# Splitting LSTM weights with one scale for all experts, and a tanh scale from a register, in a ViT block with LSTM experts

## The chip, the cores and the metric

The kernel runs on one core of a Trainium2 chip. The metric is the device time of one execution in microseconds (us). Before the change it was 702.33 us (median of 3 runs, 701.96 to 702.87).

## What is computed

The input is 128 images of 3x64x64. Each is cut into 16 patches of 768 values and embedded to 128 channels. Then come an attention block with two band masks (window 9 and 17, 8 heads of 16 channels) and a mixture of 8 experts, each of which is an LSTM over the 128 images (the batch of the LSTM is the 16 patches):

```python
h = tok(x)                                    # 2048 tokens x 128
h = h + attn(layernorm(h), qkv_w, proj_w, proj_b)
h = h + ffn(layernorm(h), router_w, router_b, Wi, Wh, b, Wo, bo)

def _expert(x_seq, Wi, Wh, b, Wo, bo):        # one of 8, for both choices of the top-2 routing
    def step(carry, xt):
        h, c = carry
        gates = xt @ Wi + h @ Wh + b
        i_, f_, g_, o_ = jnp.split(gates, 4, axis=-1)
        c = sigmoid(f_) * c + sigmoid(i_) * tanh(g_)
        h = sigmoid(o_) * tanh(c)
        return ((h, c), h @ Wo + bo)
```

Tokens that an expert wasn't chosen for enter it as zeros, and its outputs are weighted by the softmax of the two top logits.

## The kernel before

**Setup.** The 2048 tokens are four pieces of 512; two of them (streams z = 0 and 1) are worked on side by side, in two rounds (`attention(0)`, `attention(1)`, both unrolled). Per round and stream: embedding matmuls L264, bias by ScalarE L475, transposes L256, copies L465, layernorm on VectorE (statistics L670, a chain of operations on 128x8 elements for both streams at once, normalising L651), q, k and v (L291 to L294), two half-selections of k by ScalarE (L468), scores L307, masks, maxima and subtraction on VectorE (L719 to L722), Exp on ScalarE L510, sums L728, transposes L738, the product with v L331, a selection of the heads on VectorE (L752 and L756: four and four operations of 128x128), projection L338, second layernorm, router matmuls L348. Each engine has its own queue, and everything in a queue runs in the order in which it is written; semaphores join the queues. `warm_up` (L271) issues matmuls whose result nobody reads.

**Expert weights.** `w32` holds W_in and W_hid of the 8 experts in float32 (128 x 8 x 1024). SyncE loads them with the bias row `base` after the second patches (L180 to L186). GpSimd subtracts `base` from W_in (L923, eight operations of 128x512), SyncE then loads the gate bias (L186), GpSimd doubles the cell gate (L930). VectorE takes the largest absolute value per row and expert (`weights_top`, L595, eight reductions of 128x1024, spread over three places of the two rounds), makes powers of two of them (`weights_power`, round 1), GpSimd reduces those across partitions (L936), writes the inverse scales (L940 to L946), multiplies the weights (L950, eight of 128x1024), ScalarE rounds them to float16 (`weights_high`, L484), and GpSimd writes the float16 remainder (L954). Then `w_ready` lets TensorE and ScalarE begin the loop.

**Routing.** After round 1 VectorE finds the two top experts of all tokens (L791 to L812), TensorE transposes masks and weights (L359), ScalarE copies them (L543, L544), and they go to DRAM and come back broadcast to all partitions (L207, L191, L195).

**The loop.** 128 steps of the LSTM: 8 unrolled, 14 x 8 in a hardware loop, 8 unrolled. All 8 experts and both choices run at once, in two groups g of four experts, half a step apart. Gates come from six matmul passes of four (L375 from the inputs, L388 from the hidden state; float16 high and low parts). ScalarE applies tanh to the gates i, f, g (128x384) and to gate o (128x128), both at L549, with the inverse of the weights' scale as a pointer to one value per partition (`unscale[:, g:g+1]`). VectorE forms the products L830 and the cell state L837; TensorE transposes gate o (L396) and the cell state (L398); ScalarE takes its tanh (L554, an immediate scale of 0.5); VectorE forms the hidden state as float16 high and low parts (L847, L854, L859) and masks the input of the step after next (L868). GpSimd weights the state for the output (L971, L976). TensorE's output matmuls (L417, L419) of the 8 steps before lie in all steps but the first 8.

## Time and profile before

| | before |
|---|---|
| median of 3 runs | 702.33 us |
| profiled execution | 700.48 us |
| its span | 698.7 us |
| setup, up to the first gate matmul | 175.9 us |
| PE busy | 626.9 us (90%) |
| DVE busy | 524.0 us (75%) |
| ACT busy | 336.8 us (48%) |
| POOL busy | 274.8 us (39%) |

PE is TensorE's matmul side and PEld its weight loads, DVE is VectorE, ACT ScalarE, POOL GpSimd, SP SyncE. Rows of the profile name an engine, a line of the kernel, the operation, what it writes and reads, and how long it was busy. Since one engine works for the next, idle time in a row's brackets, and what ended it, tells more than busy shares. A row "x4" merges four operations of one line; its time runs from the first start to the last end.

### The profile page before, as it was taken

The page shows a single profiled execution, that of the slowest core. Times are in us where ns is not written, and L with a number is a line of the kernel's source. Part 1 is how long each engine was busy: PE and PEld are TensorE (multiplying, and loading weights), DVE is VectorE, ACT ScalarE, POOL GpSimd, SP SyncE. Part 2 cuts the span into 40 slices and gives each one's busy share as a digit, 9 for nine tenths or more (in the row PEclk, how much of TensorE's full clock was granted, in tenths as well). Part 3 has the DMA queues.
Part 4 walks back from the last instruction along what each step waited for, and adds up shares of the span by engine and source line. Part 5 has one row for each costly group of instructions (what it writes and reads, how often), then busy time and mean ns, then how long its engine had stood idle before and what let it go on. Part 6 is the DMA issues. An engine that isn't in the chain of part 4 may idle for free.

```text
span 698.7 us, 22139 instructions
## 1 busy us (share of the span) xinstructions
PE 626.9 (90%) x8262; PEld 292.4 (42%) x8262; DVE 524.0 (75%) x1710; ACT 336.8 (48%) x858; POOL 274.8 (39%) x570
## 2 busy tenths in 40 slices
PE   6866780556999999999999999999999999999997
PEld 2433550334334444444444444444444444444443
DVE  0579884884687877877787778777787777777875
ACT  1222233403455555555555555555555555555553
POOL 1074007960243343444343444343443443443443
PEclk9987686665999999999999999999999999999999
DMA  8950000000311121111111111122211121111120
GB/s 280 347 174 2 1 1 2 2 1 17 72 47 46 49 62 53 48 49 51 51 58 51 45 49 45 49 61 56 49 45 52 49 58 51 49 45 49 46 63 12
DMA packets 34190, 40.78 MB, mean 58 GB/s; under 512 B 7256, under 2 KB 19816, under 8 KB 34160
## 3 DMA queue, kind: packets, MB, share of 16 engines
q1 hardware_dynamic: 34160, 40.37, 19.0%
q8 instruction: 20, 0.33, 0.2%
q14 instruction: 10, 0.08, 0.0%
HBM read 39.12 MB, written 1.25 MB: 58 GB/s over the span
## 4 chain that ended last, share of the span: by engine, by line
PE 80%; DVE 11%; issue 3%; ACT 2%; POOL 2%; DMA 1%; SPq 0%; DVEq 0%; POOLq 0%
PE quad L388 27%; PE quad L375 26%; PE quad L396 9%; PE quad L398 5%; PE quad L419 5%; DVE mix L646 2%; PE quad L264 2%; DVE st L646 1%; DVE work L646 1%; PE quad L331 1%; PE quad L417 1%; PE quad L348 1%; POOL w L950 1%; DVE bn L670 1%; DMA work<-in_patches_dram 1%
## 5 line engine op out<-in xcount | busy, mean ns | idle before, releaser
L549 ACT ACTIVATE work<-quad,unscale 128x384 f32<-128x384 f32 (+1 forms) x512 | 228.3, 471 | 78.7 <-PE quad L388 76.7
L388 PE MATMUL quad<-w,h 128*32 128x512 f16 x3072 | 241.1, 382 | 0.1
L971 POOL TENSOR_TENSOR hc<-work 128x128 f32<-128x128 f32 x256 | 125.4, 490 | 289.2 <-DVE h L859 200.8
L375 PE MATMUL quad<-w,xm 128*32 128x512 f16 x3072 | 233.6, 381 | 1.0 <-DVE xm L868 1.0
L830 DVE SCALAR_TENSOR_TENSOR work<-work 128x256 f32<-128x256 f32 x256 | 114.6, 448 | 51.0 <-ACT work L549 51.0
L554 ACT ACTIVATE work<-quad 128x128 f32<-128x128 f32 x256 | 71.1, 278 | 152.4 <-PE quad L398 145.7
L388 PEld LDWEIGHTS quad<-w,h 128*32 128x32 f16 x3072 | 70.7, 94 | 124.7 <-DVE h L847 49.3
L976 POOL TENSOR_TENSOR mix<-hc 128x64 f32 (+1 forms) x256 | 82.9, 324 | 44.9 <-POOL hc L971 43.6
L859 DVE TENSOR_TENSOR h<-work,h 128x128 f16<-128x128 f32 x256 | 75.7, 296 | 26.7
L375 PEld LDWEIGHTS quad<-w,xm 128*32 128x32 f16 x3072 | 67.4, 95 | 62.1 <-DVE xm L868 24.1
L847 DVE SCALAR_TENSOR_TENSOR h<-quad,work 128x128 f16<-128x128 f32 x256 | 73.0, 285 | 25.5 <-ACT work L554 15.2
L396 PE MATMUL quad<-cst,work 128*128 128x128 f32 x256 | 84.2, 329 | 0.5 <-ACT work L549 0.5
L398 PE MATMUL quad<-cst,work 128*128 128x128 f32 x256 | 76.1, 297 | 0.1
L837 DVE SCALAR_TENSOR_TENSOR work<-work 128x128 f32<-128x128 f32 x256 | 72.6, 283 | 4.4
L396 PEld LDWEIGHTS quad<-cst,work 128*128 128x128 f32 x256 | 35.5, 139 | 96.2 <-ACT work L549 53.7
L854 DVE SCALAR_TENSOR_TENSOR work<-quad,work 128x128 f32<-128x128 f32 x256 | 71.4, 279 | 0.0
L868 DVE TENSOR_TENSOR xm<-xT,work 127x512 f16<-127x512 f16 x128 | 53.7, 420 | 6.7 <-DMA work<-scr_m 6.7
L419 PE MATMUL quad<-mix,wo 128*128 (+1 forms) x256 | 49.9, 291 | 1.1 <-POOL mix L976 1.1
L271 PE MATMUL quad<-tokw 128*128 128x512 f32 x54 | 30.1, 704 | 18.5 <-ACT work L510 18.5
L398 PEld LDWEIGHTS quad<-cst,work 128*128 128x128 f32 x256 | 36.0, 140 | 5.3 <-DVE work L837 0.6
L419 PEld LDWEIGHTS quad<-mix,wo 128*128 128x128 f32 x256 | 36.8, 190 | 3.2 <-POOL mix L976 1.3
L923 POOL TENSOR_TENSOR w<-w,mix 128x512 f32<-128x512 f32 x8 | 12.6, 1606 | 35.0 <-DMA mix<-in_w_in_dram 35.0
(142 smaller groups left out, 401.6 us busy)
## 6 DMA issues: line engine op xcount, KB each, us to landing
work<-scr_c SPq DMA_DIRECT2D x64, 256.0 KB, 3.1
work<-scr_m SPq DMA_DIRECT2D x64, 128.0 KB, 2.9
work<-in_patches_dram SPq DMA_DIRECT2D x4, 768.0 KB, 5.6
mix<-in_patches_dram SPq DMA_DIRECT2D x4, 768.0 KB, 6.9
w<-in_w_in_dram SPq DMA_DIRECT2D x1, 2048.0 KB, 12.0
mix<-in_w_in_dram SPq DMA_DIRECT2D x1, 2048.0 KB, 18.0
w<-in_w_hid_dram SPq DMA_DIRECT2D x1, 2048.0 KB, 22.1
out_dram<-h SPq DMA_DIRECT2D x16, 64.0 KB, 2.5
```

The lines of the kernel that those rows point to most:

```text
L375: pe.matmul(gates(g, par)[32 * q:32 * q + 32], xm[:, par, part, 32 * e:32 * e + 32], w16[:, e, w, :], start=n == 0, stop=False)
L388: m = pe.matmul(gates(g, par)[32 * q:32 * q + 32], h16[:, 1 - par, part, 32 * e:32 * e + 32], w16[:, e, w, :], start=False, stop=n == 2)
L396: pe.transpose(turned[g][:, 0:P], gt[:, g, 3 * P:4 * P], ident)
L398: pe.transpose(turned[g][:, P:2 * P], gt[:, g, 4 * P:5 * P], ident).then_inc(pair["tr_ready"][g], 1)
L419: m = pe.matmul(yT_bank, wo[:, n - 1, :], mix[:, n - 1, tokens], start=False, stop=n == EXPERTS)
L549: act.activation(gt[:, g, gates], gate_bank[g][par][:, gates], ACT.Tanh, scale=unscale[:, g:g + 1]).then_inc(pair[ready][g], 1)
L830: dve.scalar_tensor_tensor(out=prod[:, g, :].rearrange("p (a u) -> p a u", u=P), in0=gt[:, g, 0:2 * P].rearrange("p (a u) -> p a u", u=P), ...
L837: dve.scalar_tensor_tensor(out=gt[:, g, 4 * P:5 * P], in0=prod[:, g, P:], scalar=0.5, in1=prod[:, g, 0:P], op0=ALU.mult, op1=ALU.add).then ...
L847: dve.scalar_tensor_tensor(out=h16[:, par, 0, cols(g)], in0=turned[g][:, 0:P], scalar=1.0, in1=thc[:, g, :], op0=ALU.add, op1=ALU.mult).th ...
L859: dve.tensor_tensor(h16[:, par, 1, cols(g)], hs[:, par, cols(g)], h16[:, par, 0, cols(g)], ALU.subtract).then_inc(pair["low_ready"][g], 1)
L971: pool.tensor_tensor(hc[:, cols], hs[:, par, cols], cst_s[:, half, in_half * SEQ + g * HALF:in_half * SEQ + (g + 1) * HALF], ALU.mult).the ...
L976: pool.tensor_tensor(mix[:, 4 * g:4 * g + 4, bass.ds(s * PATCHES, PATCHES)], by_choice[:, :, 0, :], by_choice[:, :, 1, :], ALU.add).then_i ...
```

## The change

One scale serves all experts. It comes from a bound: each row's sum of absolute values (over both matrices) instead of its maximum, times 2^-10; `W_TOP` falls from 1024 to 16. ScalarE makes the sums in round 0 (`weights_sum`, Abs with an accumulator), GpSimd reduces the 8 columns across partitions, VectorE makes the power of two (`weights_power`, now at the end of round 0). ScalarE scales and rounds in one operation (`weights_high`, now Identity with a pointer scale, six experts early in round 1 and two later); VectorE writes the remainder (`weights_low`, three places). GpSimd's multiplication and subtraction, its 8 small copies and `w_ready` are gone. The first half of the heads' selection goes from four VectorE operations to one ScalarE operation per stream, and the second half keeps its four. SyncE issues the loads of the expert weights ahead of the second patches. The gates' tanh takes its scale from a register of ScalarE, which is loaded once before the loop. The diff, cut to its core (declarations and names left out):

```diff
@@ constants @@
-W_TOP = 1024.0
+W_TOP = 16.0
+SUM_SCALE = 2.0 ** -10
...
+        def head_parts(z):
+
+            heads = quads[z][:, :, 0:256].rearrange("p j (t h q) -> p h j t q", t=ROW_TILES, h=2)
+            return ([heads[:, h] for h in range(2)],
+                    B[z]["oT"].rearrange("p (t j q) -> p j t q", t=ROW_TILES, j=4))
 
...
@@ -174,12 +180,12 @@
+            sp.dma_start(w32[:, :, 0, :], w_in.rearrange("e p n -> p e n")).then_inc(S["w_in_in"], 16)
+            sp.dma_start(base, w_in[:, BIAS_ROW, :].partition_broadcast(P)).then_inc(S["w_in_in"], 16)
+            sp.dma_start(w32[:, :, 1, :], w_hid.rearrange("e p n -> p e n")).then_inc(S["w_hid_in"], 16)
             for z in range(STREAMS):
...
                 load_patches(z, 1)
-            sp.dma_start(w32[:, :, 0, :], w_in.rearrange("e p n -> p e n")).then_inc(S["w_in_in"], 16)
-            sp.dma_start(base, w_in[:, BIAS_ROW, :].partition_broadcast(P)).then_inc(S["w_in_in"], 16)
-            sp.dma_start(w32[:, :, 1, :], w_hid.rearrange("e p n -> p e n")).then_inc(S["w_hid_in"], 16)
             sp.dma_start(wo[:, :, :], w_out.rearrange("e p n -> p e n")).then_inc(S["w_out_in"], 16)
@@ -397,8 +403,12 @@
-            pe.wait_ge(S["w_ready"], 1)
+            pe.wait_ge(S["ones_ready"], 4 + 1)
+            pe.wait_ge(S["high_ready"], EXPERTS)
+            pe.wait_ge(S["w_low"], EXPERTS)
             pe.wait_ge(S["zeroed"], 1)
+            for g in range(2):
+                pe.wait_ge(pair["mixed"][g], 1)
             for z in range(STREAMS):
@@ -478,15 +488,24 @@
+            def weights_sum():
+                act.wait_ge(S["cell_ready"], EXPERTS)
+                for e in range(EXPERTS):
+                    act.activation(w16[:, e, 0:2, :], w32[:, e, :, :], ACT.Abs, scale=SUM_SCALE,
+                                   accum_out=sums[:, 0, e:e + 1]).then_inc(S["sum_ready"], 1)
             def weights_high(first, count):
+                act.wait_ge(S["scale_ready"], 1)
                 for e in range(first, first + count):
-                    act.wait_ge(S["scaled"], e + 1)
-                    act.activation(w16[:, e, 0::2, :], w32[:, e, :, :], ACT.Copy
+                    act.activation(w16[:, e, 0::2, :], w32[:, e, :, :], ACT.Identity, scale=scale
                                    ).then_inc(S["high_ready"], 1)
...
                     copy(z, i, "h1_tr", B[z]["h1_f"], 1, "h1_ready")
+                if last:
+                    weights_high(0, 6)
                 for z in range(STREAMS):
@@ -502,16 +521,12 @@
                     ins.then_inc(pair["split_ready"][z], 1)
-                if last:
-                    weights_high(0, 2)
                 for w in range(2):
...
                         embedding(0, i + 1)
-                    if last:
-                        weights_high(2 + 2 * w, 2)
                 for z in range(STREAMS):
@@ -520,10 +535,16 @@
                     ins.then_inc(pair["ax_ready"][z], 1)
+                if not last:
+                    embedding(1, i + 1)
+                for z in range(STREAMS):
+                    heads, own = head_parts(z)
+                    act.wait_ge(pair["heads_ready"][z], i + 1)
+                    own_head(z, own, heads[0], 4).then_inc(pair["half_ready"][z], 1)
                 if last:
                     weights_high(6, 2)
-                if not last:
-                    embedding(1, i + 1)
+                else:
+                    weights_sum()
                 for z in range(STREAMS):
@@ -543,10 +564,12 @@
+            unscaled = act.alloc_register("unscaled")
             def gate_tanh(g, s, par, gates, ready):
...
                     act.wait_ge(pair["gates_ready"][g], s + 1)
-                act.activation(gt[:, g, gates], gate_bank[g][par][:, gates], ACT.Tanh, scale=unscale[:, g:g + 1]
+                act.activation(gt[:, g, gates], gate_bank[g][par][:, gates], ACT.Tanh, scale=unscaled
                                ).then_inc(pair[ready][g], 1)
@@ -555,7 +578,8 @@
             IFG, O = slice(0, 3 * P), slice(3 * P, 4 * P)
-            act.wait_ge(S["w_ready"], 1)
+            act.wait_ge(S["power_done"], 5)
+            act.reg_load(unscaled, unscale.bitcast(I32)[0:1, :])
             gate_tanh(0, 0, 0, IFG, "ifg_ready")
@@ -584,30 +608,35 @@
         def _(dve):
-            LINKS = 86
+            LINKS = 78
             dve.wait_ge(S["const_in"], 16)
...
-            def weights_top(first, count):
-                dve.wait_ge(S["cell_ready"], EXPERTS)
+            def weights_power():
+                dve.wait_ge(S["sums_ready"], 1)
+                top, power, inverse = (scl[:, n:n + 1] for n in range(3))
+                dve.tensor_reduce(top, sums[:, 1, :], AX_X, ALU.max).then_inc(S["power_done"], 1)
+                dve.wait_ge(S["power_done"], 1)
+                dve.tensor_scalar(top, top, TINY, None, ALU.max).then_inc(S["power_done"], 1)
+                dve.wait_ge(S["power_done"], 2)
+                dve.tensor_scalar(power.bitcast(I32), top.bitcast(I32), EXPONENT, None,
+                                  ALU.bitwise_and).then_inc(S["power_done"], 1)
+                dve.wait_ge(S["power_done"], 3)
+                dve.tensor_scalar(inverse.bitcast(I32), power.bitcast(I32), -1.0, TWICE_BIAS,
+                                  ALU.mult, ALU.add).then_inc(S["power_done"], 1)
+                dve.tensor_scalar(unscale, power, 0.25 / W_TOP, None, ALU.mult).then_inc(S["power_done"], 1)
+                dve.wait_ge(S["power_done"], 4)
+                dve.tensor_scalar(scale, inverse, W_TOP, None, ALU.mult).then_inc(S["scale_ready"], 1)
+            def weights_low(first, count):
                 for e in range(first, first + count):
-                    dve.tensor_reduce(tops[:, e:e + 1], w32[:, e, :, :].rearrange("p a n -> p (a n)"), AX_X, ALU.max,
-                                      apply_absolute_value=True).then_inc(S["tops_ready"], 1)
-            def weights_power():
-                dve.wait_ge(S["tops_ready"], EXPERTS)
-                power, minus_inverse, inverse = (scl[:, n, :] for n in (0, 1, 5))
-                dve.tensor_scalar(tops[:, :], tops[:, :], TINY, None, ALU.max).then_inc(S["top_done"], 1)
-                dve.wait_ge(S["top_done"], 1)
-                dve.tensor_scalar(power.bitcast(I32), tops[:, :].bitcast(I32), EXPONENT, None,
-                                  ALU.bitwise_and).then_inc(S["top_done"], 1)
-                dve.wait_ge(S["top_done"], 2)
-                dve.tensor_scalar(inverse.bitcast(I32), power.bitcast(I32), -1.0, TWICE_BIAS,
-                                  ALU.mult, ALU.add).then_inc(S["top_done"], 1)
-                dve.wait_ge(S["top_done"], 3)
-                dve.tensor_scalar(minus_inverse, inverse, -1.0, None, ALU.mult).then_inc(S["power_ready"], 1)
+                    dve.wait_ge(S["scale_ready"], 1)
+                    dve.wait_ge(S["high_ready"], e + 1)
+                    dve.scalar_tensor_tensor(out=w16[:, e, 1::2, :], in0=w32[:, e, :, :], scalar=scale,
+                                             in1=w16[:, e, 0::2, :], op0=ALU.mult, op1=ALU.subtract
+                                             ).then_inc(S["w_low"], 1)
@@ -707,8 +736,7 @@
                 if last:
-                    weights_top(6, 2)
-                    weights_power()
+                    weights_low(0, 3)
                 for z in range(STREAMS):
@@ -737,29 +765,19 @@
-                if not last:
-                    weights_top(0, 3)
-                def parts(z, j):
-                    return (quads[z][:, j, 0:256].rearrange("p (t h q) -> p t h q", t=4, h=2),
-                            B[z]["oT"].rearrange("p (t j q) -> p t j q", t=4, j=4)[:, :, j, :])
-                for z in range(STREAMS):
-                    dve.wait_ge(pair["heads_ready"][z], i + 1)
+                if last:
+                    weights_low(3, 1)
+                for z in range(STREAMS):
+                    heads, own = head_parts(z)
+                    dve.wait_ge(pair["half_ready"][z], i + 1)
                     for j in range(4):
-                        heads, own = parts(z, j)
-                        count[0] += 1
-                        ts(own, heads[:, :, 0, :], own_col(4), None, ALU.mult).then_inc(S["dve_done"], 1)
-                    for j in range(4):
-                        heads, own = parts(z, j)
-                        dve.wait_ge(S["dve_done"], i * LINKS + (count[0] - 3 + j))
-                        ins = stt(own, heads[:, :, 1, :], own_col(5), own, ALU.mult, ALU.add)
+                        ins = stt(own[:, j], heads[1][:, j], own_col(5), own[:, j], ALU.mult, ALU.add)
                     ins.then_inc(pair["oT_ready"][z], 1)
...
                 if not last:
-                    weights_top(3, 3)
+                    weights_power()
                 for_all = lambda z: slice((i * STREAMS + z) * SUPER, (i * STREAMS + z + 1) * SUPER)
@@ -812,6 +830,7 @@
             dve.sem_inc(S["ck_ready"])
+            weights_low(4, 4)
@@ -932,32 +951,9 @@
-            pool.wait_ge(S["power_ready"], 1)
-            pool.partition_all_reduce(scl[:, 2:4, :].rearrange("p a e -> p (a e)"),
-                                      scl[:, 0:2, :].rearrange("p a e -> p (a e)"), P, bass.bass_isa.ReduceOp.max
-            pool.tensor_scalar(scl[:, 4, :], scl[:, 3, :], -W_TOP, None, ALU.mult).then_inc(S["scale_ready"], 1)
-            pool.tensor_scalar(unscale8[:, :], scl[:, 2, :], 0.25 / W_TOP, None, ALU.mult).then_inc(S["prep_done"], 1)
-            for e in range(EXPERTS):
-                pool.tensor_copy(unscale[q, e // 4:e // 4 + 1], unscale8[q, e:e + 1]).then_inc(S["ones_ready"], 1)
-            for e in range(EXPERTS):
-                pool.tensor_scalar(w32[:, e, :, :], w32[:, e, :, :], scl[:, 4, e:e + 1], None, ALU.mult
-            for e in range(EXPERTS):
-                pool.wait_ge(S["high_ready"], e + 1)
-                pool.tensor_tensor(w16[:, e, 1::2, :], w32[:, e, :, :], w16[:, e, 0::2, :], ALU.subtract
-            pool.sem_inc(S["w_ready"])
...
+            pool.wait_ge(S["sum_ready"], EXPERTS)
+            pool.partition_all_reduce(sums[:, 1, :], sums[:, 0, :], P, bass.bass_isa.ReduceOp.max
+                                      ).then_inc(S["sums_ready"], 1)
```

## Rows read from the trace of the kernel before

**Rows 1.** TensorE's timeline, loop: start, us, engine, line, operation [idle <-releaser]

```profile
416.19 0.33 PE L396 MATMUL quad<-cst,work 128*128 128x128 f32 x1
416.37 0.33 PE L398 MATMUL quad<-cst,work 128*128 128x128 f32 x1
...
417.86 0.33 PE L396 MATMUL quad<-cst,work 128*128 128x128 f32 x1
418.03 0.27 PE L398 MATMUL quad<-cst,work 128*128 128x128 f32 x1
...
420.13 0.33 PE L396 MATMUL quad<-cst,work 128*128 128x128 f32 x1
```

**Rows 2.** Timeline of VectorE in the loop, the cell state of group 0

```profile
416.03 0.29 DVE L837 SCALAR_TENSOR_TENSOR work<-work 128x128 f32<-128x128 f32 x1
```

**Rows 3.** Timeline of ScalarE in the setup, round 1

```profile
107.43 1.27 ACT L468 ACTIVATE mix<-quad,cst 128x512 f32<-128x512 f32 x2 [1.97 <-PE quad L307]
115.01 1.06 ACT L484 ACTIVATE w<-w 128x1024 f16<-128x1024 f32 x1 [6.31 <-POOL w L950]
...
128.48 1.99 ACT L484 ACTIVATE w<-w 128x1024 f16<-128x1024 f32 x2
```

**Rows 4.** VectorE's timeline in the setup

```profile
24.81 1.11 DVE L651 TENSOR_SCALAR work<-work,st 128x128 f32<-128x128 f32 x4
...
38.70 1.63 DVE L646 TENSOR_TENSOR work<-work,cst 128x512 f32<-128x512 f32 x1
...
78.18 0.34 DVE L646 TENSOR_TENSOR st<-bn 128x8 f32<-128x8 f32 x3
...
88.78 0.87 DVE L670 BATCH_NORM_STATS2 bn<-work 128x6 f32<-128x128 f32 x4 [0.39 <-ACT work L465]
...
119.52 0.69 DVE L728 TENSOR_REDUCE st<-work 128x32 f32<-128x512 f32 x1 [7.86 <-ACT work L510]
...
126.44 1.47 DVE L646 TENSOR_TENSOR mix<-mix,st 128x512 f32<-128x512 f32 x1
...
146.41 5.71 DVE L646 TENSOR_TENSOR st<-bn 128x8 f32<-128x8 f32 x3
...
175.29 0.76 DVE L868 TENSOR_TENSOR xm<-xT,work 127x512 f16<-127x512 f16 x2 [6.74 <-DMA work<-scr_m]
```

**Rows 5.** Timeline of GpSimd in the setup

```profile
38.04 12.57 POOL L923 TENSOR_TENSOR w<-w,mix 128x512 f32<-128x512 f32 x8 [34.96 <-DMA mix<-in_w_in_dram]
...
100.38 0.40 POOL L936 PARTITION_ALL_REDUCE scl<-scl  x1 [39.70 <-DVE scl L610]
107.61 0.27 POOL L940 TENSOR_SCALAR scl<-scl 128x8 f32<-128x8 f32 x1 [6.83 <-issue]
...
135.22 16.71 POOL L954 TENSOR_TENSOR w<-w 128x1024 f16<-128x1024 f32 x8
```

**Rows 6.** TensorE's timeline in the setup, transposes

```profile
82.62 0.66 PE L256 MATMUL quad<-cst,work 128*128 128x128 f32 x4 [2.04 <-DVE work L651]
...
156.23 1.12 PE L256 MATMUL quad<-cst,work 128*128 128x128 f32 x4 [7.40 <-DVE work L651]
```

**Rows 7.** Windows of the start; last column: GB/s by DMA

```profile
0.00:12.00 12.00, 5.49 (x10) 2.54 (x11) 0.00 (x0) 0.00 (x0) 2.54 (x14) 1.00 0.83 291
15.00:42.00 27.00, 19.31 (x274) 11.18 (x273) 14.44 (x44) 7.21 (x12) 3.96 (x3) 0.90 0.99 348
```

**Rows 8.** Groups by form, 213:698 us: busy us, mean ns | idle before

```profile
L549 ACT ACTIVATE work<-quad,unscale 128x128 f32<-128x128 f32 x238 | 86.0, 361 | 0.0
...
L976 POOL TENSOR_TENSOR mix<-hc 128x64 f32 x224 | 72.2, 322 | 40.7 <-POOL hc L971 40.7
...
L554 ACT ACTIVATE work<-quad 128x128 f32<-128x128 f32 x239 | 66.4, 278 | 144.4 <-PE quad L398 137.8
...
L976 POOL TENSOR_TENSOR mix<-hc 128x64 f32<-128x64 f32 x16 | 5.6, 348 | 1.3
```

**Rows 9.** Line L976: duration min/median/max, ns (POOLq: GpSimd's sequencer)

```profile
L976 POOLq FUSED_REGOPS  x240: 46/46/46, 182.0 to 662.7; - x120
```

24 lines of the change are left out of this document (5 added, 19 removed).

## The prediction

> **What bounds the kernel now.** I read the page first: the chain that ended last is mostly TensorE's, so I split the run where the recurrent loop begins (about 176 us) and read the two parts apart.
>
> *The loop (176 to 697 us, 128 steps).* The timeline of TensorE shows that it is issued without rest, so what counts is by how much two starts lie further apart than the same two instructions elsewhere. In a step that also carries output work, the transposes L396 and L398 of group 0 start 0.18 us apart, the same pair of group 1 0.17 us; the period is 3.94 us [rows 1]. VectorE's cell product L837 of group 0 ends at 416.32, 0.05 before L398 starts [rows 1, 2]: that transpose waits for the cell state by 0.01 to 0.02 us, about 0.015. The next cell state descends from the tanh of gates i, f, g of group 0, which ScalarE starts when TensorE finishes the gates. So this tanh stands in a closed ring of no slack: if it gets slower, each step gets longer by all of it; if it gets faster, a step gains 0.015 us and then TensorE's own order is the bound.
>
> *The setup (0 to 176 us).* Here VectorE, ScalarE and TensorE hand work to each other, and GpSimd's weight work stands between them in two places. First, ScalarE's Exp of the second round is queued behind `weights_high(0, 2)`, which waits for GpSimd: it idles 6.31 us [rows 3], and VectorE, done with its last score subtraction at 111.66, idles 7.86 us before L728 [rows 4]. Second, GpSimd's eight subtractions L954 run from 135.22 to 151.93 [rows 5]; three VectorE operations on 128x8 elements take 5.71 us in that time, the same three 0.34 us in round 0 [rows 4]. One GpSimd subtraction there takes 2.09 us (16.71/8), so each of the three waited for about one of them. After the setup the routing comes back from DRAM: VectorE idles 6.74 us before the first masked input at 175.29 [rows 4].
>
> **The change part by part**, against the profiled execution (700.48 us, of which 698.7 span; the median of the runs is 1.85 above it, and I take the difference as it is to the median).
>
> 1. *Maxima, scale and split leave GpSimd.* The wait of 6.31 us goes. What is late next is nothing but the Exp itself, since its input is there at 111.66: the L728 that started at 119.52 starts at about 111.6, as L728 follows the subtraction in round 0. -7.9 us.
> 2. *The softmax of round 1 without GpSimd.* One of its subtractions took 1.47 instead of 0.69 us [rows 4] and three more took 0.2 to 0.45 us too long in the same way: -1.8, of which 0.2 comes back as the second Exp is then the later one. -1.6.
> 3. *The layernorm after it.* 5.71 becomes 0.34: -5.4.
> 4. *TensorE's clock behind that hole.* Four transposes took 1.12 us at 156.23 after an idle 7.40 us, and 0.66 us at 82.62 after 2.04 us [rows 6]. With the hole gone the second round looks like the first, from the transposes to the last router matmul: 4.5 instead of 5.4 us. -0.8; bounds 0 and -1.5.
> 5. *Half of the heads' selection goes to ScalarE* (an ACTIVATE of 128x512 with a pointer scale, 0.69 us: a pair takes 1.27 [rows 3]) in the place of four VectorE operations (1.04 us). Only stream 1 is on the path, once in each round: -0.3 each.
> 6. *Loads of the expert weights ahead of the second patches.* The base rows now are 8.1 MB into the queue. By 12 us 3.5 MB have moved, and from 15 to 42 us the rate is 348 GB/s [rows 7], so with up to 0.7 MB of lag in the queue they land at 25 to 27 us instead of 38.0 [rows 5]. GpSimd's subtraction L923 then runs from about 26 to 38.5, where VectorE has the normalising L651 (from 24.81 [rows 4]), two additions with 3.6 us of idle time behind them and copies from PSUM. What it slowed before were the score additions (38.70: 1.63 instead of 0.69 us [rows 4]; four such in all, 3.2 us, but stream 1's alone on the path). I take -1.8 in round 0; bounds -2.6 and 0. The patches still land by 36 and 41 us, before the embeddings of round 1 begin (42.9 and 55 us). SyncE's queue: the gate bias goes out once L923 is done, some 12 us earlier than now.
> 7. *The new chain of the bound, in round 0.* ScalarE has the second half-selection done at about 71.0 (1.8 earlier than the heads allow now). Eight Abs with an accumulator follow. No row shows an accumulator: below, the pitch of a 128x1024 ACTIVATE, 0.93 us (two in 1.99, one 1.06 [rows 3]); above, that plus one small instruction of 0.27; I take 1.06, nearer the row that has the same shape. It ends at 79.6. Then the reduction across partitions, 0.14 + 7.2 us until its successor runs [rows 5] (half as many columns; I take no gain). VectorE now waits for this in `weights_power`, and behind it are queued the two xT subtractions, the logits and the first statistics of round 1; who waits for those is all of round 1. 87.0 + 1.1 (five dependent small operations) + 1.6 = 89.7, against 88.78 now [rows 4]. With pitch 0.93 it is 88.6, with 1.2 90.8; where term 6 gives nothing, 1.8 more, where it gives 2.6, 0.8 less. From here on the setup is later by +0.9, bounds -1.0 and +3.8. This includes term 6 and the 0.3 of round 0. ScalarE's two h2 copies, queued behind the eight Abs, end at 80.9 and the next transpose is due at 81.2: covered, and 0.8 late at the upper pitch.
> 8. *The rest of the split.* `weights_high(0, 6)` on ScalarE is 6 x 0.93 = 5.6 us from 89.6, where ScalarE now idles 6.1 us in wait for the normalised rows: nothing. `weights_low(0, 3)` on VectorE, each at most twice the 0.69 us of a 128x512 operation, replaces 3.1 us of maxima: nothing, as the copies of stream 1 behind it idle 0.44 us. One more sits in front of the half-selection, 1.1 us, covered by TensorE's work on stream 1. `weights_low(4, 4)` is 4.6 us from 167.4 and delays the zeroing to 172.8, covered by the idle time up to 175.29 [rows 4] with 2.5 us left. Without that cover it would cost 4.6. ScalarE's register load waits only for itself, between 172.6 and 178: nothing.
> 9. *The tanh with a scale from a register.* The 128x128 tanh with a pointer takes 361 ns, the one with an immediate 278 ns [rows 8]: a register could save 0.083 us of latency. What a register operand costs, no ScalarE row shows. The nearest is GpSimd's L976, whose address comes from a register in the loop and is fixed in the last body: idle 40.7/224 = 0.18 us before it, against 1.3/16 = 0.08 [rows 8], so 0.10, of which 0.046 is register arithmetic [rows 9] that a loaded value doesn't need. I take a cost of 0.055, nearest that row; bounds 0 and 0.10. Net -0.03 per tanh, so the 0.015 of the ring goes in 120 steps, and about 0.03 in the first 8, which carry no output: -2.0. With the cost at 0.10: +0.02 x 120 = +2.4. With none: still -2.2, by the ring.
>
> The Trainium skill (ScalarE: Activation LUTs, What ACT_TABLE_LOAD costs) puts each pointer operand at about 93 ns; the rows' 83 ns agree. Taken per step along the ring, it would make 128 x 0.093 = 11.9 us; the ring's own slack says 2.0.
>
> Sum: +0.9 - 7.9 - 1.6 - 0.3 - 5.4 - 0.8 - 2.0 = -17.1 us. 702.33 - 17.1 = 685.2.
>
> **The rivals.**
> - *A: the loop gains the tanh in full.* If TensorE's order is looser than the starts say, 128 x 0.083 = 10.6 replaces 2.0: 676.6. For it: the first 8 steps do wait on this way. Against: in the other 120 the pair of starts is within 0.015 us of the pair that does not wait [rows 1].
> - *B: GpSimd's train meets the first layernorm.* If the base rows land at 24 us or before, which takes a queue that runs some 10% faster from 12 us on than the mean, VectorE's small operations with two inputs each wait for a subtraction of 1.57 us (12.57/8 [rows 5]), as three did at 146.41. Three to five of them: +5, so 690. For it: the chain ends at 24.8, close to the landing. The Trainium skill (SBUF — State Buffer, Who interferes with whom) says that tensor_scalar in a 2-port mode also takes the pair shared with GpSimd. By that the eight L651 would be blocked as well, those of stream 1 with 2.8 us of slack: as a mechanism here, four waits of 1.2 us less the slack, +2, 687.2. No row has an L651 beside GpSimd.
> - *C: a dear register.* At a cost of 0.10 to 0.20 us the ring grows by 0.02 to 0.12 us: 689.6 to 701.6.
> - *D, the other side: slower than before.* The same mechanism at its place, between the end of the gates' matmuls and the start of the tanh in ScalarE's sequencer. The setup's 15.1 us are eaten from 15.1/120 = 0.126 net, a cost of 0.21 per tanh; at 0.25 it is 702.3 - 15.1 + 20 = 707.2. Against: the GpSimd row is at 0.10 with its arithmetic.
> - *E: Abs needs another table*, two loads of 1.28 us and a drain in round 0: +2.5, 687.7. The profile has one load in all for Identity, Copy, Exp and Tanh. I count it within the forecast's range.
> - *F: the change doesn't relieve the Exp*, because the reduction is so late that `weights_high(0, 6)` blocks the copies behind it. It has 6 us of slack over what term 7 needs; I count it with C's tail.
>
> **How the numbers follow.** Forecast 0.64 (its own range 682 to 689), A 0.06, B 0.09, C 0.14, D 0.05, F 0.02. The range runs from 680.5 (term 7 at its lower end, term 4 at -1.5, and the 4.4 us in which TensorE has no instructions at 36.8 down to the 1.7 of round 1) to 692.0 (B, or C up to a cost of 0.12). A, most of C and D lie outside, 0.2. Within 0.2% is about what a measurement of this kernel can tell from no change: 700.9 to 703.7. Faster 0.92, same 0.02, slower 0.06.
>
> **What would show it.** In the changed profile: no idle time over 1 us on VectorE before the first L728-like reduction of round 1; three statistics additions at 0.34 us in both rounds; the first statistics of round 1 at 88.6 to 90.7, behind an idle time of VectorE that the all-reduce ends; a period of 3.93 us in the loop's steps with output (3.94 now); the tanh of 128x128 near 280 ns; GpSimd's first subtraction at 25 to 27 us. I am wrong if the loop's period moves by more than 0.03 us either way, or if the round-1 statistics start after 93 us.

## The result, and the profile after

| | before | after |
|---|---|---|
| median | 702.34 us (4 runs, 701.96 to 702.87) | 679.75 us (4 runs, 678.28 to 681.21) |
| profiled execution, its span | 700.48, 698.7 us | 679.73, 677.9 us |
| first gate matmul | 175.87 us | 160.69 us |
| first and last row of outputs (L417, after: L427) | 210.58, 691.93 us | 195.80, 670.20 us |
| last row of outputs to the end of the span | 6.8 us | 7.7 us |

After/before is 0.9678 (95% interval 0.9656 to 0.97): 22.6 us faster. The forecast was 685.2 with a range from 680.5 to 692.0, so the time fell out of the range by 0.75 us, below it. By the table the two spans part by 15.2 us up to the first gates, get back 0.4 in the first eight steps, part by 6.95 more over the 120 steps between the two rows of outputs, and get back 0.9 in the tail: 20.8 us.

VectorE's timeline of the kernel after, in the setup (the lines answer to rows 4; L756 is the old L728, L699 the old L670, L675 the old L646, L887 the old L868, L680 the old L651, L619 the first line of `weights_power`):

```profile
25.35 4.11 DVE L680 TENSOR_SCALAR work<-work,st 128x128 f32<-128x128 f32 x4
29.38 4.97 DVE L680 TENSOR_SCALAR mix<-mix,st 128x128 f32<-128x128 f32 x4
...
51.49 0.68 DVE L756 TENSOR_REDUCE st<-work 128x32 f32<-128x512 f32 x1
...
83.04 1.11 DVE L680 TENSOR_SCALAR mix<-mix,st 128x128 f32<-128x128 f32 x4
84.06 0.15 DVE L619 TENSOR_REDUCE scl<-sums 128x1 f32<-128x8 f32 x1
...
89.16 0.87 DVE L699 BATCH_NORM_STATS2 bn<-work 128x6 f32<-128x128 f32 x4 [1.31 <-ACT work L475]
...
112.32 0.68 DVE L756 TENSOR_REDUCE st<-work 128x32 f32<-128x512 f32 x1
...
124.70 1.25 DVE L766 STREAM_TRANSPOSE work<-work 128x1024 f32<-128x1024 f32 x1 [0.87 <-ACT work L478]
...
135.69 0.87 DVE L699 BATCH_NORM_STATS2 bn<-mix 128x6 f32<-128x128 f32 x4
136.59 0.34 DVE L675 TENSOR_TENSOR st<-bn 128x8 f32<-128x8 f32 x3
...
152.48 4.87 DVE L637 SCALAR_TENSOR_TENSOR w<-w,scl 128x1024 f16<-128x1024 f32 x4 [0.22 <-DVE work L830]
157.41 0.48 DVE L838 MEMSET work<- 128x512 f32 x1
...
160.11 0.76 DVE L887 TENSOR_TENSOR xm<-xT,work 127x512 f16<-127x512 f16 x2 [1.94 <-DMA work<-scr_m]
```

Both holes of round 1 are gone: the L756 of 112.32 follows the subtraction before it with no idle time, and the three additions take 0.34 us at 136.59 where they took 5.71 [rows 4]. New is the start: the eight normalising operations L680 of round 0 take 4.11 and 4.97 us instead of 1.11 and 1.11. And L619, the operation that had to wait for the new all-reduce, starts right behind the work ahead of it.

GpSimd's timeline in the same kernel (answers to rows 5) says with whom L680 shares its time, and when the reduction runs:

```profile
25.67 9.82 POOL L942 TENSOR_TENSOR w<-w,mix 128x512 f32<-128x512 f32 x8 [22.59 <-DMA mix<-in_w_in_dram]
...
82.14 0.47 POOL L955 PARTITION_ALL_REDUCE sums<-sums  x1 [33.05 <-ACT w L495]
```

ScalarE's timeline, first and last of the eight sums, then the six high parts in round 1:

```profile
73.60 1.05 ACT L495 ACTIVATE w<-w 128x1024 f16<-128x1024 f32 x1
74.54 0.19 ACT L495 ACTIVATION_READ_ACCUMULATOR w<-w 128x1 f32 x1
...
80.87 1.04 ACT L495 ACTIVATE w<-w 128x1024 f16<-128x1024 f32 x1
...
89.88 6.33 ACT L501 ACTIVATE w<-w,scl 128x1024 f16<-128x1024 f32 x6
```

The eight sums take 8.3 us, 1.04 each. TensorE's timeline in the loop (answers to rows 1; L402 and L404 are the transposes, L429 the output matmul):

```profile
402.31 0.33 PE L402 MATMUL quad<-cst,work 128*128 128x128 f32 x1
402.48 0.28 PE L404 MATMUL quad<-cst,work 128*128 128x128 f32 x1
402.59 0.41 PE L429 MATMUL quad<-mix,wo 128*128 x2
...
406.19 0.33 PE L402 MATMUL quad<-cst,work 128*128 128x128 f32 x1
```

A step is 3.88 us, before 3.94 [rows 1]. The period moved by 0.06 us, which is one of the two signs by which the prediction said that it would be wrong (more than 0.03 us). ScalarE's groups by form for the tanh (answers to rows 8):

```profile
L572 ACT ACTIVATE work<-quad 128x384 f32<-128x384 f32 x256 | 125.8, 491 | 102.6 <-PE quad L394 102.6
L572 ACT ACTIVATE work<-quad 128x128 f32<-128x128 f32 x256 | 69.6, 272 | 0.0
```

### The profile page after: what moved, and what is told of

It reads as the page before. It is cut to its first block, busy times and chain, and to the rows that moved or that the text cites. A ratio compares the mean times of both kernels' runs of the same rounds, so it can differ in the third digit from the quotient of the medians.

```text
span 677.9 us, 22153 instructions
## 1 busy us (share of the span) xinstructions
PE 618.1 (91%) x8262; PEld 288.3 (43%) x8262; DVE 514.2 (76%) x1696; ACT 301.9 (45%) x878; POOL 228.7 (34%) x544
## 4 chain that ended last, share of the span: by engine, by line
PE 83%; DVE 10%; issue 3%; ACT 2%; DMA 2%; POOL 0%; SPq 0%; DVEq 0%; POOLq 0%
PE quad L394 27%; PE quad L381 26%; PE quad L402 10%; PE quad L429 5%; PE quad L404 4%; PE quad L270 2%; PE quad L277 1%; DVE mix L675 1%; DVE work L680 1%; PE quad L337 1%; DVE work L675 1%; DVE mix L680 1%; PE quad L427 1%; PE quad L344 1%; DVE bn L699 1%
## 5 line engine op out<-in xcount | busy, mean ns | idle before, releaser
L967 POOL TENSOR_TENSOR hc<-work 128x128 f32<-128x128 f32 x256 | 125.0, 488 | 336.7 <-issue 176.2
L572 ACT ACTIVATE work<-quad 128x384 f32<-128x384 f32 (+1 forms) x512 | 182.1, 382 | 102.6 <-PE quad L394 102.6
L849 DVE SCALAR_TENSOR_TENSOR work<-work 128x256 f32<-128x256 f32 x256 | 117.3, 458 | 46.9 <-ACT work L572 46.8
L402 PE MATMUL quad<-cst,work 128*128 128x128 f32 x256 | 84.2, 329 | 0.4 <-ACT work L572 0.4
L402 PEld LDWEIGHTS quad<-cst,work 128*128 128x128 f32 x256 | 35.6, 139 | 96.0 <-issue 95.4
L404 PE MATMUL quad<-cst,work 128*128 128x128 f32 x256 | 70.6, 276 | 0.1
L887 DVE TENSOR_TENSOR xm<-xT,work 127x512 f16<-127x512 f16 x128 | 54.1, 423 | 1.9 <-DMA work<-scr_m 1.9
L429 PE MATMUL quad<-mix,wo 128*128 (+1 forms) x256 | 51.1, 296 | 0.8 <-POOL mix L972 0.8
L429 PEld LDWEIGHTS quad<-mix,wo 128*128 128x128 f32 x256 | 37.4, 193 | 3.0 <-POOL mix L972 1.0
L404 PEld LDWEIGHTS quad<-cst,work 128*128 128x128 f32 x256 | 35.8, 140 | 0.7 <-DVE work L856 0.7
L277 PEld LDWEIGHTS quad<-tokw 128*128 128x128 f32 x54 | 12.2, 240 | 22.9 <-issue 22.9
## 6 DMA issues: line engine op xcount, KB each, us to landing
mix<-in_patches_dram SPq DMA_DIRECT2D x4, 768.0 KB, 10.6
```

The costliest lines, as they stand in the source:

```text
L402: pe.transpose(turned[g][:, 0:P], gt[:, g, 3 * P:4 * P], ident)
L404: pe.transpose(turned[g][:, P:2 * P], gt[:, g, 4 * P:5 * P], ident).then_inc(pair["tr_ready"][g], 1)
L429: m = pe.matmul(yT_bank, wo[:, n - 1, :], mix[:, n - 1, tokens], start=False, stop=n == EXPERTS)
L572: act.activation(gt[:, g, gates], gate_bank[g][par][:, gates], ACT.Tanh, scale=unscaled).then_inc(pair[ready][g], 1)
L849: dve.scalar_tensor_tensor(out=prod[:, g, :].rearrange("p (a u) -> p a u", u=P), in0=gt[:, g, 0:2 * P].rearrange("p (a u) -> p a u", u=P), ...
L967: pool.tensor_tensor(hc[:, cols], hs[:, par, cols], cst_s[:, half, in_half * SEQ + g * HALF:in_half * SEQ + (g + 1) * HALF], ALU.mult).the ...
```

## The experiments

Three questions: what the loop gained and by which instruction (e1 to e4); how the two holes of the setup hang together (e9); what the early loads, the reduction and the heads' selection did (e5 to e8, e10, e11), where two of my terms missed.

### Which tanh makes the loop shorter

**e1_pointer**: all tanh take the scale from the column in SBUF again.

```diff
-ACT.Tanh, scale=unscaled
+ACT.Tanh, scale=unscale
```

> The changed kernel with the gates' tanh taking its scale from the pointer again, all else as changed. Theory R (a ring through the tanh of group 0's gates i, f, g binds a step, and the register shortens it): a body of 8 steps goes back from 31.80 to 32.27 us, the first 8 steps lose about 1, in all 686 to 687.5 us. Rival (what the loop gained came from elsewhere, say from the order in which the setup ends, or from the clock): body 31.8, time 679 to 681. By the forecast's size of the ring's slack (0.015 us a step) it would be 682.

Measured: 686.11 us (683.22 to 689.04), ratio to before 0.9763 (0.9721 to 0.9805); its fastest run lies above every run of the change (678.28 to 681.21). Eight steps are 32.28 us instead of 31.79: 0.061 us per step, 7.4 in 120. The first tanh takes 581 instead of 491 ns, the other 361 instead of 272: a pointer costs 90 ns in both sizes. TensorE's timeline in the loop of e1_pointer:

```profile
404.50 0.33 PE L402 MATMUL quad<-cst,work 128*128 128x128 f32 x1
404.69 0.33 PE L404 MATMUL quad<-cst,work 128*128 128x128 f32 x1
404.85 0.41 PE L429 MATMUL quad<-mix,wo 128*128 x2
```

From L402 to the output matmul it is 0.35 us, after the change 0.28 (402.31 to 402.59). The wait for the cell state shows in two places: L404 starts 0.02 later, and it takes 0.33 instead of 0.28 us, which holds up what follows by another 0.05. The weight loads (PEld) show the same: that of L404 comes 0.18 us after that of L402 (404.50 and 404.68) where the change has 0.11 (402.31 and 402.42), and that of L429 0.27 after it instead of 0.21.

**e2_pointer_g0ifg** gives the pointer back to group 0's i, f, g tanh alone, **e3_pointer_rest** to all others.

```diff
 e2:
+ACT.Tanh, scale=unscale if (g, ready) == (0, "ifg_ready") else unscaled
 e3:
+ACT.Tanh, scale=unscaled if (g, ready) == (0, "ifg_ready") else unscale
```

> The pointer for one tanh in four only: gates i, f, g of group 0. Theory R: the body is 32.2 to 32.3 us as with all four, the whole time within 1 us of that run (685 to 687). Rival (every tanh adds its share, since ScalarE's queue as a whole is late): a quarter of the difference, body 31.9, 681.5.

> The pointer for the other three tanh (gate o of both groups, gates i, f, g of group 1), the register for group 0's i, f, g. Theory R: body 31.8 us, time 679.5 to 681 (up to 1 us more in the first 8 steps, where group 1's tanh is waited for). Rival (every tanh adds its share): body 32.15, 684.5.

Measured: e2 687.19 us (683.05 to 688.44), ratio 0.9759 (0.9722 to 0.9795), eight steps 32.28. e3 678.45 us (677.83 to 679.06), ratio 0.9653 (0.9632 to 0.9675), eight steps 31.80. One tanh out of four makes the whole difference; with three of the four at the dear form nothing is lost. The ring that the prediction named is shown: what binds is the tanh of group 0's gates i, f, g, and of its 0.09 us the step feels 0.06.

**e4_immediate**: the scale as a constant in the instruction.

```diff
-ACT.Tanh, scale=unscaled
+ACT.Tanh, scale=2.0 ** -8
```

> The tanh scale as an immediate, 2^-8, which is the value that the register holds for these inputs. It prices the register operand. If a register costs what the forecast took (0.055 us after a wait), ScalarE starts the tanh 0.05 us earlier after the gates' last matmul (idle before the 128x384 tanh of group 0 falls from 0.28 to 0.23 us); the time stays within 0.5 us of the changed kernel (679.7) if TensorE's own order binds now, and falls by 3 to 6 us if the ring still binds. If a register costs nothing: idle time and time as in the changed kernel.

Measured: 679.25 us (675.64 to 682.6), ratio 0.9652 (0.96 to 0.9704), eight steps 31.79, the tanh 490 and 272 ns. The register costs nothing beside a constant.

### The two holes are in series

**e9_high_late**: the kernel before; ScalarE's eight high parts all stand behind the Exps of round 1.

```diff
-                if last:
-                    weights_high(0, 2)
                 for w in range(2):
-                    if last:
-                        weights_high(2 + 2 * w, 2)
                 ...
-                    weights_high(6, 2)
+                    weights_high(0, 8)
```

> The kernel before with one thing changed: ScalarE's casts of the high weight parts of all eight experts stand behind the second round's exponentials instead of between them, so the exponentials no longer wait for GpSimd's scaling. Theory T (the holes are in series: what the exponentials' wait gives, GpSimd's train of subtractions takes back, since that train still starts at about 135 us and ends at about 152 us and the second layernorm's small operations stall on it): the first row sum of the softmax starts about 7 us earlier (about 112 us), the second layernorm's statistics about 7 us earlier (about 138 us), but its small operations then take 12 to 14 us instead of 5.7 and more of them run one per subtraction; the first masked input moves by 2 us at most, the time is 700.3 to 703. Rival (the exponentials' wait is worth its full length alone): 694.4 to 696, the first masked input near 168 us.

Measured: 701.42 us (699.5 to 703.96, 10 runs), ratio 0.9986 (0.9969 to 1.0004): no change that can be told. VectorE's timeline of e9_high_late:

```profile
111.59 0.68 DVE L724 TENSOR_REDUCE st<-work 128x32 f32<-128x512 f32 x1
...
137.31 0.87 DVE L666 BATCH_NORM_STATS2 bn<-mix 128x6 f32<-128x128 f32 x4
138.22 5.64 DVE L642 TENSOR_TENSOR st<-bn 128x8 f32<-128x8 f32 x3
143.89 2.04 DVE L650 SCALAR_TENSOR_TENSOR st<-st 128x8 f32<-128x8 f32 x1
145.85 2.16 DVE L646 TENSOR_SCALAR st<-st 128x8 f32<-128x8 f32 x1
148.04 2.04 DVE L642 TENSOR_TENSOR st<-st 128x8 f32<-128x8 f32 x1
150.11 2.05 DVE L647 TENSOR_SCALAR st<-st 128x8 f32<-128x8 f32 x1
152.19 0.17 DVE L646 TENSOR_SCALAR sti<-st 128x8 int32<-128x8 int32 x1
...
174.65 0.76 DVE L864 TENSOR_TENSOR xm<-xT,work 127x512 f16<-127x512 f16 x2 [6.74 <-DMA work<-scr_m]
```

GpSimd's timeline of the same run:

```profile
135.45 16.68 POOL L950 TENSOR_TENSOR w<-w 128x1024 f16<-128x1024 f32 x8
```

The Exp's wait is gone (111.59 for 119.52 [rows 4]), and the last statistics come 8.2 us earlier. All of it is taken back in the next row: GpSimd's train still ends at 152.1, and now seven small operations instead of three take about 2 us each, among them TENSOR_SCALARs on 128x8. The first masked input moves by 0.64 us. So term 1 is worth its 7.9 us only with GpSimd's train gone as well. The reverse (the train gone, the Exp still waiting) was not run.

### Round 0: what the early loads cost

**e5_loads_back**: the change, with the weight loads behind the second patches again.

```diff
-            sp.dma_start(w32[:, :, 0, :], ...)      # ... and base, and w_hid
             for z in range(STREAMS):
                 sp.wait_ge(pair["embedded"][z], 1)
                 load_patches(z, 1)
+            sp.dma_start(w32[:, :, 0, :], ...)      # ... and base, and w_hid
```

> The changed kernel with the loads of the expert weights behind the second patches again. The eight normalising L680 in round 0, which took 4.11 + 4.97 us beside GpSimd's subtraction, take 1.11 each; GpSimd starts at 38 us. Theory S (those 7 us are mostly given back in the same round, because TensorE otherwise stands 4.4 us without instructions at 36.8 while the DMA queue is full, and because the score additions then wait for GpSimd): the idle time of 4.4 us is back, the statistics of round 1 start at 87.5 to 89 us against 89.16, the time is 678 to 680. Rival (the 7 us are a full loss): statistics at 82 to 83, time 673.

**e6_hold**: the change; GpSimd begins its subtractions only when stream 1 of round 0 is normalised.

```diff
+            pool.wait_ge(pair["xn_ready"][1], 1)
             pool.wait_ge(S["w_in_in"], 32)
```

> The changed kernel, with the early loads, but GpSimd's subtraction L942 held back until the first layernorm has written stream 1. L680 takes 1.11 us each. Theory S: TensorE's stand without instructions at about 36.8 lasts 3 to 4.4 us as long as the queue is full (until about 41 us), the score operations of round 0 wait for GpSimd in part; statistics of round 1 at 86.5 to 88.5, time 677.5 to 679.5. Rival (the stand is short once the weights are in, 0.5 to 1.7 us): statistics at 84 to 85.5, time 675 to 676.5.

Measured: e5 679.47 us (678.16 to 682.2), ratio 0.9664 (0.9643 to 0.9685): as the change itself. e6 674.72 us (673.21 to 677.72), ratio 0.9614 (0.958 to 0.9647): 5.0 us below the change, the best version here. TensorE's timeline around the scores of stream 1, round 0; first the kernel after, then e5_loads_back, then e6_hold:

```profile
43.99 0.37 PE L313 MATMUL quad<-mix 32*32 32x64 f32 x19
44.85 1.31 PE L313 MATMUL quad<-mix 32*32 32x64 f32 x109 [0.49 <-issue]
```

```profile
37.99 0.39 PE L313 MATMUL quad<-mix 32*32 32x64 f32 x19
42.79 1.71 PE L313 MATMUL quad<-mix 32*32 32x64 f32 x109 [4.42 <-issue]
```

```profile
36.50 0.39 PE L313 MATMUL quad<-mix 32*32 32x64 f32 x19
39.44 1.43 PE L313 MATMUL quad<-mix 32*32 32x64 f32 x109 [2.55 <-issue]
```

In the middle of these matmuls TensorE stands with nothing to wait for ("issue"): 4.42 us with the loads late. In the change the scores come 7.5 us later than in e6, since L680 was blocked, and the stand is only 0.49 us: most of what the block takes is given back by the shorter stand and by score operations that no longer meet GpSimd's train, as they did in the kernel before (38.70 [rows 4]). With the hold there is no block (the L680 take 1.11 and 1.11 us), the stand is shorter too, 2.55 us, and the train ends at 37.95, ahead of the score operations. The first L756 is at 45.44 (after: 51.49, before: 49.40), the first statistics of round 1 at 84.21 (after: 89.16), the first masked input at 155.14 (after: 160.11). What TensorE's stand waits for, the profile does not show, so its cause stays open. This one lies where the transfers are dense (375 GB/s from 36.5 to 40 us in e6), but in round 1 of the kernel after TensorE stands 2.00 us in the same way before 129.60, at 3 to 5 GB/s.

**e10_before_early** and **e11_before_early_hold**: the kernel before with the early loads, without and with the hold.

> The kernel before with only the early weight loads of the change. Theory S: GpSimd's eight subtractions start at 25 to 27 us and the first round's normalising, or what DVE does next, stalls on them by up to 7 us (0.34 us per operation becomes 1 us or more), the query copies are 4 to 8 us later, TensorE's stretch without instructions (about 4.4 us in the kernel before) shrinks to about 0.5 us, and the second round's first statistics stand within 1.5 us of the 88.8 us of the kernel before; time 701 to 703.5. Rival (the stall is not given back): second round's statistics 5 to 7 us later, 707 to 710.

> The kernel before with the early weight loads, and GpSimd's subtractions held back until the first round's second stream is normalised. If the 5 us that this hold gave on top of the change belong to the first round alone (the loads and the hold, whatever the weight split), they come here too: second round's statistics at 84 to 85 us instead of 88.8, time 697 to 698.5. Rival (the gain needs the new split, because behind the second round GpSimd's chain of scaling sets the time): the maxima of the weights on DVE and the all-reduce move with the round, so this rival expects the statistics earlier but the first masked input and the time unchanged, 701 to 703.

Measured: e10 701.07 us (698.29 to 704.76, 10 runs), ratio 0.9985 (0.9961 to 1.0009). Its profile is no test of the block: the base rows landed 1.8 us later than in the change, GpSimd began at 27.47, and VectorE was through with L651 at 27.4. So its statistics of round 1 stand at 85.09, like those of e11 (85.87), neither as expected. It was also the fastest of ten runs that go from 698.29 to 704.76. In the kernels with early loads GpSimd begins between 25.57 (e1) and 27.47 us (e10), and L651 and its like end at 27.4 if nothing blocks them: whether there is a block is left to the run, and the times of all these kernels scatter by some us. e11 698.91 us (696.88 to 699.24), ratio 0.9927 (0.9902 to 0.9951): 3.8 us below before, with the first masked input at 172.74 instead of 175.29. Loads and hold are thus worth 3 to 4 us without the new split too; the rival is out, though the gain was below the 4 to 5 us expected.

### Round 0: what the reduction costs

**e7_reduce**: the all-reduce of the change over 16 columns instead of 8, as before, and behind it an ordinary GpSimd instruction that waits for it.

```diff
...
-            pool.partition_all_reduce(sums[:, 1, :], sums[:, 0, :], P, ReduceOp.max)
+            pool.partition_all_reduce(sums[:, 2:4, :], sums[:, 0:2, :], P, ReduceOp.max)
+            pool.wait_ge(S["sums_ready"], 1)
+            pool.tensor_scalar(spare[:, :], sums[:, 3, :], 1.0, None, ALU.mult)
```

> The changed kernel with the reduction across partitions over 16 columns, as before the change, and with one small GpSimd operation right behind it that nobody waits for. Theory P (the reduction is short, and the 6.8 us behind it before the change are GpSimd's change back to ordinary instructions): VectorE begins the power of two by 84.1 as in the changed kernel, GpSimd's small operation starts 6.5 to 7.2 us after the reduction. Theory Q (16 columns take long, 8 are short): VectorE idles until about 89.5 and the small operation follows at once. The time stays within 1 us of 679.7 under P, is 684 to 685 under Q.

Measured, one run: 681.01 us, 1.3 us above the change where at most 1 was expected. In its profile the first gate matmuls, from 159.99 to 165.39, ran at a granted clock of 0.68 and took 5.40 us, where the same ones took 3.75 us at 1.00 in the change; that is 1.65 us, more than the difference. GpSimd's and VectorE's timelines of e7_reduce:

```profile
80.35 0.52 POOL L958 PARTITION_ALL_REDUCE sums<-sums  x1 [29.64 <-ACT w L496]
87.73 0.27 POOL L962 TENSOR_SCALAR spare<-sums 128x8 f32<-128x8 f32 x1 [6.87 <-issue]
```

```profile
81.25 1.10 DVE L681 TENSOR_SCALAR mix<-mix,st 128x128 f32<-128x128 f32 x4
82.27 0.15 DVE L620 TENSOR_REDUCE scl<-sums 128x1 f32<-128x8 f32 x1
```

GpSimd's own next instruction comes 6.87 us after the reduction (6.83 in [rows 5]), but VectorE reads the result at 82.27, at most 1.4 us after the reduction's end, with no wait. Line L962 of the same trace, by operation (POOLq is GpSimd's sequencer):

```profile
L962 POOLq MODIFY_POOL_CONFIG  x2: 88/88/88, 80.8 to 80.8; - x2
```

A change of GpSimd's configuration stands between the reduction and the next ordinary instruction, from 80.8 on. The reduction itself is quick; the 6.9 us belong to GpSimd's way back, and only who waits for GpSimd's next instruction pays. Before the change that was the whole chain of scaling. The Trainium skill (GPSIMD Engine Reference, Instruction dispatch) has a load of about 6 us before the first call of a newly loaded routine; the 6.87 us agree in size, here on the way back to ordinary instructions. That they are that load, no run shows.

In the change the way back isn't gone. GpSimd's next ordinary instruction there is the first weighting of the state, L967 in the loop. Its rows (GpSimd and its sequencer), then VectorE's and TensorE's that wait behind it, all from the kernel after:

```profile
L967 POOLq MODIFY_POOL_CONFIG  x30: 11/11/11, 166.2 to 610.8; - x30
172.91 0.45 POOL L967 TENSOR_TENSOR hc<-work 128x128 f32<-128x128 f32 x1 [90.30 <-issue]
```

```profile
173.40 0.29 DVE L873 SCALAR_TENSOR_TENSOR work<-quad,work 128x128 f32<-128x128 f32 x1 [0.57 <-POOL hc L967]
```

```profile
174.14 0.40 PE L394 MATMUL quad<-w,h 128*32 128x512 f16 x4 [0.36 <-DVE h L878]
```

In e7, whose extra instruction had taken the way back long before, the same first instruction starts as soon as VectorE has made its input:

```profile
167.08 0.47 POOL L973 TENSOR_TENSOR hc<-work 128x128 f32<-128x128 f32 x1 [79.08 <-DVE h L879]
```

So in the change it comes 12.2 us after the first gate matmul, in e7 7.1 (1.65 of them the slow start), before 5.6. From the end of those first gate matmuls to the first row of outputs it is 31.36 us in the change (164.44 to 195.80), 30.67 in e7 (165.39 to 196.06) and 30.80 before (179.78 to 210.58). By these traces the late GpSimd costs the change about 0.7 us, and a small instruction behind the reduction takes that away; the time of e7's one run is too uncertain to show it.

### The half of the heads' selection

**e8_half_dve**: stream by stream, VectorE selects both halves again.

```diff
...
-                    own_head(z, own, heads[0], 4).then_inc(pair["half_ready"][z], 1)
...
+                        ts(own[:, j], heads[0][:, j], own_col(4), None, ALU.mult)
```

> The changed kernel with both halves of the heads' selection on VectorE again. By the forecast each round's path gets 0.3 us longer: from the end of the heads' last matmul of stream 1 to the end of its selection 2.2 us instead of 1.9, time 680.0 to 680.8. Rival: the ScalarE operation and its handover cost what they save, no difference.

Measured: 677.55 us (675.18 to 681.11), ratio 0.9645 (0.9602 to 0.9688), not to be told from the change. From the transposes to the last statistics, round 1, it is 12.22 us (122.24 to 134.46) instead of 10.99 (124.70 to 135.69). Of these 1.2 us, 0.9 is that the second stream's projection (L344, eight matmuls) takes 2.08 instead of 1.16 us, and 0.3 the selection. The 0.9 can't be put down to the edit: e1 to e4 select on ScalarE like the change, and their L344 takes 2.07 or 2.08 us too. TensorE's timeline in round 1, the kernel after, then e1_pointer:

```profile
133.30 1.16 PE L344 MATMUL quad<-projw,mix 128*128 128x128 f32 x8
...
141.04 1.11 PE L262 MATMUL quad<-cst,work 128*128 128x128 f32 x4 [3.15 <-DVE work L680]
```

```profile
132.06 2.07 PE L344 MATMUL quad<-projw,mix 128*128 128x128 f32 x8
...
140.32 0.66 PE L262 MATMUL quad<-cst,work 128*128 128x128 f32 x4 [1.87 <-DVE work L680]
```

These are the two levels of TensorE's granted clock: in the change it is 1.00 (2.4 GHz) in the L344 of 133.30 and 0.50 (1.2 GHz) in the L262 of 141.04, in e1 the other way round. The slow stretch lies at another place from one execution to the next. e8's time doesn't show the 0.3 us, because in its profile the start went 2 to 3 us better (GpSimd began at 27.05 and blocked less). The edit had one more effect: with no selection ahead of them the sums came earlier, and the reduction ran at 70.98 instead of 82.14. The first statistics of round 1 still came 11.8 us after the last of round 0 (change: 11.35), so the chain of the bound is not on the path.

## Why the prediction was right or wrong, point by point

The first masked input moved from 175.29 to 160.11, by 15.18 us. Step by step:

- **Term 1, the Exp's wait: right in size.** 119.52 became 112.32; less the 0.38 us by which round 1 starts later it is -7.6, forecast -7.9. I held it to be free of the hole behind it; e9 shows that it is not, by itself it moves the first masked input by 0.64 us.
- **Term 2, the softmax without GpSimd: right.** From the first L756 to the transposes 12.38 us instead of 13.89: -1.5, forecast -1.6.
- **Term 3, the layernorm: right.** From the last statistics to the routing 11.07 us instead of 16.43: -5.4, as forecast.
- **Term 4, TensorE's clock behind the hole: right in size, its place left to the execution.** In the change's own profile the transposes of round 1 still take 1.11 us, though the idle time before them fell from 7.40 to 3.15 us, and it is the projection one step earlier that got quicker (L344: 1.16 instead of 2.08 us). With term 5 that makes 10.99 instead of 12.10 us, -1.1, as the two together were forecast; that this sum fits in this profile is luck. In e1 to e3, with the same setup, the transposes take the forecast 0.66 us after 1.80 to 1.87 us of idle time, and from the last statistics to the routing it is 10.06 us (10.05 in e2), 1.0 less than in the change; there the projection is the slow one.
- **Term 5, half of the selection on ScalarE: right** for round 1, 0.3 us by e8.
- **Term 6, the early loads: wrong.** The landing was right (GpSimd starts at 25.67, forecast 25 to 27), its consequence was not. I looked at the score additions and let the eight L680 pass, although GpSimd's train lay on them; I had them only as a variant of rival B, at +2 us. They took 9.0 instead of 2.1 us, and the first L756 came at 51.49 instead of 49.40: +2.1 for a forecast of -1.8. The Trainium skill (SBUF — State Buffer, Who interferes with whom) has tensor_scalar in a 2-port mode among those that take the shared pair, and the trace agrees: L680 has one tensor input, and each waits for a subtraction (9.82/8 = 1.23 us), while under e6's hold none does.
- **Term 7, the chain of the bound: wrong, the other way.** The sums end at 81.9 (forecast 79.6), as their start came 2.6 us later while the pitch of 1.04 was right (1.06). But I then added 0.14 + 7.2 us for the reduction, reading GpSimd's idle time in [rows 5] as its latency for everybody. It is GpSimd's alone (e7): `weights_power` starts at 84.06 without a wait. The first statistics of round 1 at 89.16 instead of 89.7 is luck, the sum of two errors of opposite sign: the idle time before them (1.31 us) is ended by ScalarE's copy, and not by the all-reduce as the prediction had it. ScalarE's two h2 copies, which were to end at 80.9, began at 81.91.
- **Term 8, the rest of the split: right.** `weights_high(0, 6)` took 6.33 us, `weights_low(4, 4)` 4.87 us from 152.48 on, and the zeroing that follows ends 1.9 us before the first masked input.
- **Term 9, the tanh: this step failed.** The forecast was -2.0, made of a register cost of 0.055 us (measured: none, e4) and a ring slack of 0.015 us per step (measured: 0.06, e1 and e2). With the ring's slack as I had it the register's price would hardly have mattered. I took the slack from the start distance of L396 and L398 alone, 0.18 against 0.17 us. The other part was in the same rows: L398 takes 0.33 us in group 0 and 0.27 in group 1 [rows 1], and in e1 the weight load behind it comes 0.06 us later than in the change. 0.01 and 0.05 make 0.06 us. The 120 steps gave 6.95 us for a forecast of 1.8. The ring itself and what bounds the gain (0.06 of the tanh's 0.09 us, then TensorE's own order) were right; the size of the slack was not.
- **The first eight steps and the tail** were forecast at -0.2 for the eight and nothing for the tail; they gave +0.4 and +0.9. In the first eight the term left out is GpSimd's way back from the reduction, about 0.7 us by e7; without it they would be at about -0.3. In the tail the last sixteen output matmuls took 3.16 instead of 2.05 us. The kernel before does that too in other executions: in e9, whose loop is that of before, they take 3.57 us, and from the last row of outputs to the end it is 8.2 instead of 6.8 us.
- **The profiled execution of before** lay 1.85 us under the median, and I carried this over. That of after lies at its median. By e9's tail, 1.5 us of it lie there. So of the 5.45 us between 685.2 and 679.75, 5.15 are the loop's 120 steps (6.95 for 1.8), 0.1 the setup (15.18 for 15.1) and 1.85 the offset; against them stand 0.6 of the first eight steps (+0.4 for -0.2) and 0.9 of the tail. That is 5.6; the rest is rounding. That the setup as a whole came within 0.1 us is luck in part: term 6 was 3.9 us too favourable, and the wait that term 7 put in for the reduction did not come.
- **The range.** By the three items that the prediction names for its lower edge the sum is 685.2 - 1.9 - 0.7 - 2.7 = 679.9 and not 680.5; 679.75 lies below both. The loop's slack was not among these items.

Of the rivals, A (the loop gains the tanh in full, 10.6 us) was too much: the ring opened by 0.06 us, then TensorE's own order binds, as the forecast had it. Its 676.6 us nevertheless lie nearer to the measured time than the forecast. B's second variant happened, though the base rows landed later than B asks for; most of it was given back in the same round. C and D fell with e4, E didn't come (no idle time for a table stands before the sums), F neither (the copy behind `weights_high(0, 6)` starts at 96.11 at once).

## What to carry to other kernels

Read the slack of a closed ring from starts and durations together: compare both with the same instructions where they don't wait. Ask of every idle time behind a special instruction whether the result was late or only the engine, by looking at who else reads it; and ask where the engine's idle time goes when its next instruction moves. And before a transfer is moved ahead, list what its consumer will run beside; a wait of one line that keeps GpSimd away from eight short VectorE operations was worth 5 us here.

## What the runs showed of the hardware

- A scale from a ScalarE register costs what a constant does (491 and 490 ns for 128x384, 272 and 272 for 128x128); a pointer costs 90 ns more (581, 361).
- An ACTIVATE with an accumulator on 128x1024 has a pitch of 1.04 us; its read-out of 0.19 us overlaps the next one.
- After a PARTITION_ALL_REDUCE GpSimd's next ordinary instruction, if it stands right behind, starts 6.8 to 7.6 us later (6.83 before, 6.87 in e7, 7.61 in e9), while VectorE can read the result within 1.4 us. If it is due only later, the time falls there: in the change 6.7 us from the configuration at 166.2 to L967 at 172.91, 90 us behind the reduction.
- TensorE's slow stretches lie differently from one execution to the next: with the same setup the eight matmuls of L344 took 1.16 us once and 2.07 or 2.08 four times (e1 to e4), the four of L262 1.11 us once and 0.66 us in e1 to e4.
- A VectorE operation with one tensor input and scalars from SBUF waits for a GpSimd operation with two inputs: 1.0 to 1.2 us for 128x128 instead of 0.28, 2.04 to 2.16 us for 128x8 instead of 0.17 (e9).
